# Local cross-attention on one core: index of two pairs spread by TensorE, keys ahead of values, another order of the last tiles

### Which function is being tuned?

```python
def rmsnorm(x, gamma):
    ms = jnp.mean(x * x, axis=-1, keepdims=True)
    return x * jax.lax.rsqrt(ms + EPS_RMS) * gamma
# x (1, 2048, 256); ctx (1, 1601, 256); index (1, 2048), drawn from 0..63
# H = 16 heads, hd = 16
q = split(rmsnorm(x_tokens, gamma_q) @ Wq.T)
kn = rmsnorm(ctx, gamma_kv)
k = split(kn @ Wk.T)
v = split(kn @ Wv.T)
mask = (jnp.abs(ctx_pos - ctx_index_per_token[:, :, None]) <= 1)[:, None]
scores = jnp.einsum('bhqd,bhkd->bhqk', q, k) / math.sqrt(hd)
w = jnp.square(jax.nn.relu(scores))
w = jnp.where(mask, w, 0.0)
denom = jnp.maximum(w.sum(-1, keepdims=True), EPS_DEN)
out = jnp.einsum('bhqk,bhkd->bhqd', w / denom, v)
return x_tokens + out @ Wo.T
```

### What was edited?

TensorE spreads the centred index of the first two pairs (four matmuls of a one-hot column of `shift` against `off_centre`) into `ps_k`; VectorE makes the first pair's one-hot from it before it fills its part of the key table, and GpSimd makes the second pair's from a copy by ScalarE. ScalarE, not GpSimd, scales `wq`. The index transfer of the first two pairs is issued only in the far branch. The second tile of the first pair's keys is picked into `ps_v`. All five queues are written out in a new order in which keys run ahead of values; values, the second part of the index and the residuals are loaded later. GpSimd adds all three neighbours (two adds) for pairs 0 to 4 and 6, so that these are turned by one transpose per block; pairs 5 and 7 are turned by three. The last four tiles go in the order (6,0), (7,0), (6,1), (7,1), and the first two of them are stored from ScalarE's queue.

```diff
-    POOLED = PAIRS - 2
+    TURNED_THRICE = (LAST - 2, LAST)
+        LATE = ((LAST - 1, 0), (LAST, 0), (LAST - 1, 1), (LAST, 1))
-        late_y = [ps_v[:, 2 * BANK:2 * BANK + D], ps_qy[:, 1], ps_k[:, 0:D], ps_k[:, 2 * BANK:2 * BANK + D]]
+        late_y = [ps_v[:, 2 * BANK:2 * BANK + D], ps_k[:, 0:D], ps_k[:, BANK:BANK + D], ps_k[:, 2 * BANK:2 * BANK + D]]
+        spread = (ps_k[:, 2 * BANK:2 * BANK + PAIR], ps_k[:, BANK:BANK + PAIR])
+        first_keys = (ps_k[:, 0:ND], ps_v[:, 0:ND])
...
# SyncE: order of the loads
             load_x_t(0)
-            sp.dma_start(index_all[:, 0:FIRST], ...)
             load_x_t(1)
             sp.dma_start(index_all[:, FIRST:EARLY], ...)
+            load_x_t(2)
+            load_x(0)
+            sp.dma_start(index_all[:, EARLY:T], ...)
             sp.dma_start(wkv[:, :, D:2 * D], ...)
-            load_x(0)
-            load_x_t(2)
-            sp.dma_start(index_all[:, EARLY:T], ...)
+            load_x_t(3)
             load_x(1)
             sp.dma_start(wo[:], ...)
-            load_x_t(3)
             load_x(2)
             load_x(3)
...
# ScalarE
+            act.wait_ge(in_q, 16)
+            for c in range(C):
+                nc.scalar.activation(wq[:, c], wq[:, c], ACT.Copy, scale=gq[:, c]).then_inc(wq_ready, 1)
             act.wait_ge(rescale_ready, 1)
             round_rows(0, rescale, k_table, 0)
+            act.wait_ge(index_spread, 1)
+            nc.scalar.activation(second_index, spread[1], ACT.Copy).then_inc(second_index_copied, 1)
+            fill_table(table, 0, k_table, 0, (0, 2))
...
# VectorE
             split_rows(0, rescale, k_table, 0)
+            dve.wait_ge(key_centred, 1)
+            dve.wait_ge(index_spread, 1)
+            nc.vector.tensor_scalar(onehot[:, 0:PAIR], spread[0], key_off_centre[:, 0:1], None,
+                                    ALU.is_equal).then_inc(onehot_ready, 1)
             fill_table(table, 0, k_table, 0)
-            dve.wait_ge(key_ready, 2)
-            dve.wait_ge(in_index_first, 16)
-            nc.vector.tensor_scalar(onehot[:, 0:PAIR], index_all[:, 0:PAIR], key[:, 0:1], None,
-                                    ALU.is_equal).then_inc(onehot_ready, 1)
...
+            sum_heads(0)
+            multiply_keys(1)
+            sum_weights(0)
+            sum_heads(1)
+            invert_total(0)
+            multiply_keys(2)
+            sum_weights(1)
+            sum_heads(2)
+            invert_total(1)
+            multiply_keys(3)
+            sum_weights(2)
+            sum_heads(3)
+            weigh_pair(0)
+            invert_total(2)
+            multiply_keys(4)
+            sum_weights(3)
+            weigh_pair(1)
+            sum_heads(4)
+            invert_total(3)
+            weigh_pair(2)
...
+            weigh_late(6, 0)
+            invert_total(7)
+            weigh_late(6, 1)
+            weigh_late(7, 0)
+            weigh_late(7, 1)
...
# GpSimd
-                nc.gpsimd.tensor_tensor(w[:, :, 0], w[:, :, 0], w[:, :, 1], ALU.add).then_inc(summed, 1)
+                nc.gpsimd.tensor_tensor(w[:, :, 0], w[:, :, 0], w[:, :, 1], ALU.add).then_inc(half_summed, 1)
+
+            def sum_third(p):
+                w = wv[:, p % 2].rearrange(by_pair, a=2, j=NEIGHBOURS)
+                pool.wait_ge(half_summed, p + 1)
+                nc.gpsimd.tensor_tensor(w[:, :, 0], w[:, :, 0], w[:, :, 2], ALU.add).then_inc(summed, 1)
...
+            sum_two(3)
+            sum_third(3)
+            bound_pair(5)
+            sum_two(4)
+            normalise(5)
+            sum_third(4)
+            add_x(1)
+            add_x(2)
+            bound_pair(6)
+            normalise(6)
+            bound_pair(7)
+            sum_two_late(0)
+            normalise(7)
+            sum_third_late(0)
+            sum_two_late(1)
+            sum_third_late(1)
+            add_x(3)
+            add_x(4)
+            add_x(5)
...
# TensorE
-                parts = (0, 2) if p < POOLED else range(NEIGHBOURS)
+                count = NEIGHBOURS if p in TURNED_THRICE else 1
...
-            stay_awake(4)
+            stay_awake(3)
...
-            stay_awake(3)
-            pe.wait_ge(shift_ready, 2)
+            spread_index()
...
-            pe.wait_ge(first_multiplied, 1)
-            pick_tile(ps_k, onehot, table, 0, 1).then_inc(k_picked, 1)
+            pick_second(onehot, table).then_inc(k_picked, 1)
             project_q(1)
             pick_keys(1)
+            project_q(2)
             pe.wait_ge(in_v, 16)
             project_rows(cx_g, 1, v_table)
             pick_keys(2)
+            project_q(3)
...
+            pick_values(3)
+            project_out(0, 7)
+            pick_keys(6)
+            turn(2)
+            project_out(1, 7)
+            pick_values(4)
+            project_out(2, 7)
+            pick_keys(7)
+            turn(3)
+            pick_values(5)
+            project_out(3, 7)
+            turn(4)
+            pick_values(6)
+            turn(5)
+            project_out(4, 7)
+            pick_values(7)
+            project_out(5, 7)
```

More of the change, by code:

```diff
@@ L317, in _, with store_late @@
             load_x_t(4)
-            for p in range(LAST - 1):
-                store(p)
[L320 to L326, removed]
+            def store_late(i):
+                p, a = LATE[i]
+                sp.wait_ge(late_finished, i + 1)
+                sp.dma_start(y_tiles[:, 2 * p + a], xs[:, 2 * p + a]).then_inc(stored, 16)
+            for p in range(LAST - 2):
+                store(p)
+            store_late(2)
+            store(LAST - 2)
+            store_late(3)
+            sp.wait_ge(stored, 16 * (PAIRS + 2))
         @block.scalar
@@ L418, in weigh, with copy_turned_late @@
                 nc.scalar.activation(weight[:, p % 2], positive[:], ACT.Square).then_inc(weighed, 1)
-            act.wait_ge(first_q_ready, 1)
-            nc.scalar.activation(q[:, 0, 0], ps_qy[:, 0], ACT.Copy).then_inc(first_q_copied, 1)
             act.wait_ge(q_ready, 1)
             nc.scalar.activation(q[:, 0, 1], second_q, ACT.Copy).then_inc(q_copied, 1)
-            squares(0)
             copy_q(1)
             weigh(0)
+            squares(0)
+            copy_q(2)
             round_rows(1, rescale, v_table, 0)
             nc.scalar.activation(scaled_v, centre[1], ACT.Copy, scale=rescale[:]).then_inc(scaled_v_ready, 1)
-            copy_q(2)
             squares(1)
+            weigh(1)
+            copy_q(3)
+            squares(2)
             fill_table(table, 1, v_table, 0, range(NEIGHBOURS))
-            copy_q(3)
-            weigh(1)
-            squares(2)
             weigh(2)
+            squares(3)
             copy_q(4)
+            copy_q(5)
+            weigh(3)
+            squares(4)
             copy_turned(0)
[L438 to L449, removed]
+            copy_q(6)
+            weigh(4)
+            squares(5)
+            copy_q(7)
+            copy_turned(1)
+            copy_y(0)
+            weigh(5)
+            copy_turned(2)
+            squares(6)
+            copy_y(1)
+            squares(7)
+            copy_y(2)
+            copy_turned(3)
+            copy_turned(4)
+            weigh(6)
+            copy_y(3)
+            weigh(7)
+            copy_turned(5)
+            copy_y(4)
+            def copy_turned_late(i):
+                p, a = LATE[i]
                 act.wait_ge(late_turned, i + 1)
@@ L452, in _ @@
                 nc.scalar.activation(o_t[:, p % 2, :, a * P:(a + 1) * P], late_t[i], ACT.Copy).then_inc(late_turned_copied, 1)
+            copy_turned_late(0)
+            copy_turned_late(1)
+            copy_y(5)
+            copy_turned_late(2)
+            copy_turned_late(3)
+            for i in (0, 1):
+                p, a = LATE[i]
+                act.wait_ge(late_finished, i + 1)
+                act.dma_start(y_tiles[:, 2 * p + a], xs[:, 2 * p + a]).then_inc(stored, 16)
         @block.vector
@@ L553, in _, with join_far_keys, join_far_values @@
                 dve.wait_ge(far_added, 1 + 2 * PAIRS * (BLOCKS - 1))
-            def join_far(k, v):
+            def join_far_keys(p):
                 with dve.If(is_beyond > 0):
[L558 to L566, removed]
+                    dve.wait_ge(k_picked, p + 1)
+                    nc.vector.tensor_tensor(ps_k[:], ps_k[:], far_k[:, p], ALU.add).then_inc(far_k_joined, 1)
+                    dve.wait_ge(far_k_joined, p)
+            def join_far_values(p):
+                with dve.If(is_beyond > 0):
+                    dve.wait_ge(v_picked, p + 1)
+                    ps = values_bank(p)
+                    nc.vector.tensor_tensor(ps[:], ps[:], far_v[:, p], ALU.add).then_inc(far_v_joined, 1)
+                    dve.wait_ge(far_v_joined, p + 1)
             def join_first(a, picked):
@@ L572, in join_first @@
                     dve.wait_ge(picked, 1)
-                    nc.vector.tensor_tensor(ps_k[:, at], ps_k[:, at], far_k[:, 0, at], ALU.add).then_inc(far_first_joined, 1)
```

(159 more changed lines are left out.)

51 lines of the change are left out of this document (35 added, 16 removed).

### What does the profiler show before the change?

How to read it: one execution, slowest core, us unless ns; L and a number is a source line. 1 busy time by engine, 2 the same in 40 slices (tenths; PEclk the granted TensorE clock), 3 DMA queues, 4 the chain that set the end, 5 groups by cost and what they waited for, 6 DMA issues and landing times.

```text
span 67.2 us, 1038 instructions
## 1 busy us (share of the span) xinstructions
PE 59.4 (88%) x307; PEld 46.7 (70%) x307; DVE 49.7 (74%) x60; ACT 29.7 (44%) x86; POOL 33.3 (49%) x61
## 2 busy tenths in 40 slices
PE   4999976899599994799999999999999998989940
PEld 3573753788398872586888787878788887868920
DVE  4150444595999599999999999979995999392240
ACT  0920352457463910853365608363836655052200
POOL 4505058210789329095676397159418964560000
PEclk9999999999999999999999999999999999999999
DMA  0599799999999200000040004002100400403252
GB/s 0 127 339 156 213 346 383 394 361 364 366 352 332 73 4 0 0 0 0 0 156 0 0 1 165 0 0 91 70 0 0 155 1 0 156 5 134 76 189 79
DMA packets 7383, 8.55 MB, mean 127 GB/s; under 512 B 704, under 2 KB 6096, under 8 KB 7376
## 3 DMA queue, kind: packets, MB, share of 16 engines
q1 hardware_dynamic: 7200, 8.43, 38.1%
q10 hardware_dynamic: 176, 0.04, 0.3%
HBM read 6.37 MB, written 2.10 MB: 126 GB/s over the span
## 4 chain that ended last, share of the span: by engine, by line
PE 57%; DVE 17%; DMA 9%; issue 7%; SPq 3%; ACT 2%; DVEq 1%; ACTq 0%
PE ps_qy L858 18%; PE ps_qy L813 11%; DMA index_all<-index_row 9%; PE ps_k L801 8%; PE ps_t L844 6%; PE ps_v L801 6%; DVE wv L619 5%; DVE score L597 4%; DVE prod L589 3%; DVE prod L581 3%; PE ps_k L858 3%; PE ps_v L844 2%; PE ps_v L858 2%; PE ps_v L785 1%; SPq L292 1%
## 5 line engine op out<-in xcount | busy, mean ns | idle before, releaser
L813 PE MATMUL ps_qy<-wq,xt 128*128 128x256 f32 x60 | 14.5, 383 | 0.3
L597 DVE TENSOR_REDUCE score<-prod 128x96 f32<-128x1536 f32 x8 | 13.6, 1706 | 0.1
L858 PE MATMUL ps_qy<-wo,o_t 128*128 128x256 f32 x52 | 12.8, 387 | 0.0
L813 PEld LDWEIGHTS ps_qy<-wq,xt 128*128 128x128 f32 x60 | 11.0, 190 | 2.5 <-issue 1.1
L581 DVE TENSOR_TENSOR prod<-ps_k,q 128x1536 f32<-128x1536 f32 x7 | 12.3, 1757 | 0.3
L619 DVE TENSOR_TENSOR wv<-ps_v,weight_n 128x1536 f32<-128x1536 f32 (+1 forms) x8 | 12.3, 1548 | 0.0
L801 PE MATMUL ps_k<-table,onehot 128*128 128x512 f32 (+1 forms) x36 | 9.4, 377 | 2.0 <-DVE prod L589 0.9
L740 POOL TENSOR_TENSOR xs<-xs,y_sb 128x512 f32<-128x512 f32 x6 | 7.6, 1273 | 6.8 <-ACT y_sb L409 6.8
L858 PEld LDWEIGHTS ps_qy<-wo,o_t 128*128 128x128 f32 x52 | 9.4, 190 | 2.2 <-ACT o_t L404 1.2
L844 PE MATMUL ps_t<-ident,wv 128*128 128x128 f32 x60 | 7.9, 273 | 1.0 <-POOL wv L736 1.0
L801 PEld LDWEIGHTS ps_k<-table,onehot 128*128 128x128 f32 x36 | 5.9, 188 | 3.9 <-DVE prod L589 1.3
(11 more groups left out here) (71 smaller groups left out, 61.4 us busy)
## 6 DMA issues: line engine op xcount, KB each, us to landing
xs<-x SPq DMA_DIRECT2D x4, 512.0 KB, 10.1
y<-xs SPq DMA_DIRECT2D x7, 256.0 KB, 2.1
xt<-x_t SPq DMA_DIRECT2D x3, 512.0 KB, 9.9
wkv<-wkv_t SPq DMA_DIRECT2D x2, 256.0 KB, 4.8
xt<-x_t SPq DMA_DIRECT2D x2, 256.0 KB, 4.7
index_all<-index_row SPq DMA_DIRECT2D x2, 256.0 KB, 6.0
index_all<-index_row SPq DMA_DIRECT2D x1, 512.0 KB, 9.0
wq<-wq_t SPq DMA_DIRECT2D x1, 256.0 KB, 3.3
```

What stands on the lines that cost most here:

```text
L597: nc.vector.tensor_reduce(score[:, p % 2], prod[:].rearrange("p (n d) -> p n d", d=HD), AX_X, ALU.add).then_inc(scored, 1)
L813: last = nc.tensor.matmul(to, xt[:, c, at + a * P:at + (a + 1) * P], wq[:, c], start=c == 0, stop=c == C - 1)
L858: last = nc.tensor.matmul(to, o_t[:, p % 2, c, a * P:(a + 1) * P], wo[:, c], start=c == 0, stop=c == C - 1)
```

### How long did it take before?

| what | value |
|---|---|
| time, median of 3 | 68.35 us (68.11 to 68.67) |
| profiled execution, its own time | 69.09 us |
| its span in the trace | 67.2 us |
| TensorE (PE) busy | 59.4 us, 88% of the span |
| VectorE (DVE) busy | 49.7 us, 74% |
| GpSimd (POOL) busy | 33.3 us, 49% |
| ScalarE (ACT) busy | 29.7 us, 44% |
| chain that ended last | PE 57%, DVE 17%, DMA 9%, issue 7% |

### What happened to the run time?

The edit saved 5.0% of the run time.

The kernel after took 65.22 us (median of four, 64.58 to 66.93) beside 68.47 us before (now a median of four too, 68.11 to 68.67): 3.25 us less. The ratio is 0.950, with a 95% interval of 0.941 to 0.959. Medians here are over all executions of a kernel, ratios only over those that no disturbance lengthened, so the two can differ by some tenths of a microsecond.

The account below looks back on a forecast made before the run. TensorE and VectorE, both nearly full, were taken to bound the kernel. VectorE's waits falling 4.5 us, less 1.3 and 0.7 us given back, made 2.5 us, within what TensorE is spared: 65.8 us, range 64.0 to 67.7 us.

Parts of the forecast that it names:

- the relief: TensorE's transposes: GpSimd adds all three neighbours in six of eight pairs, so 72 become 48, worth 2.6 to 3.1 us.
- What bounds the kernel: Steady stage, 27.7 us: TensorE busy 26.71 and VectorE 26.47, so both must lose work or waiting.
- The sum: VectorE's waits: 4.5 us less, minus 1.3 and 0.7 us given back, makes 2.5 us, just inside what TensorE is spared.
- the first key products: VectorE's wait of 2.2 us for its first two key products: 1.4 us comes off.
- the waits for weights from ScalarE: VectorE's waits of 2.5 us for weights made by ScalarE: 2.3 us comes off.
- the inverses: VectorE's waits of 1.2 us around the inverses: the last term, called the rest, takes 0.8 us off.
- The earlier one-hot: At the start: one-hot before the key table is filled, without the index transfer; no size of its own given.
- What is given back: Pair 6's two half-pair adds between values and turn cost 1.3 us; evenly loaded engines lose about 0.7 us more.
- friction: TensorE and VectorE, evenly loaded, should lose about 0.7 us to each other in the new order.
- The way to the other side: GpSimd's queue: normalisations behind long adds cost VectorE about 0.6 us in six pairs; slower tail, 69.0 us; slower-by-over-1% chance 0.07.

### Why was the prediction right on the time, and which steps were not?

Here "the relief" means the 24 transposes that TensorE no longer does because GpSimd adds the third neighbour. The prediction was 65.8 us (64.0 to 67.7) and faster by over 1% with 0.82; measured were 65.22 us after 68.47 us, ratio 0.950. Taken one by one:

- **What bounds the kernel: right.** It said that TensorE and VectorE are both nearly full, so that both must lose work or waiting. With TensorE's 24 transposes put back alone, the new kernel took 67.94 us (0.982 of before instead of 0.950). With these transposes taken out alone of the old kernel, it took 69.57 us (1.0105), and with GpSimd's added add moved behind the normalisation either 69.6 us or, where TensorE kept its full clock, 67.1 to 68.0 us (0.981). Neither half brings the whole gain: at best 1.2 us for the new order with the new start, and 1.3 us for the relief in the old order.

- **The main cause** of the measured time is TensorE's relief, which the new order lets through in full and without a drop of its clock (1.00 in all four executions, to 0.1%). The relief is worth 2.2 us by the ratios (0.982 less 0.950, of 68.85 us) and 1.8 us in the traces, where VectorE falls behind from 1.52 to 3.32 us once the transposes are back. The prediction had it at 2.6 to 3.1 us, as a ceiling; by the traces the term was too large, by the ratios, uncertain by 0.8 us, that is open. The order and the start together, without the relief, are worth 1.2 us (0.982). With the 1.3 us of the relief in the old order that makes 2.5 us; that the whole is worth more than its two parts, 3.4 us by the ratio, is likely but within the intervals.

- **The sum was built on one engine's waits that were in part the other's.** It took, of VectorE's waits, 1.4 us off the first key products, 2.3 us off the waits for weights from ScalarE, 0.8 us off the inverses, 4.5 us in all. These waits fell by 0.7, 2.1 and 0.6 us, 3.4 us in all. The second term was right, and in the first the wait for the second key product, 0.71 us, went as forecast, while the wait for the first one stayed (1.47 and 1.46 us). But most of what was called waiting for ScalarE was TensorE. In the old kernel ScalarE copies an output projection (`copy_y`) before it makes the weights, and at 44.25 and 50.55 us it made them right behind a copy that had waited 1.15 us for TensorE; a copy of queries at 21.78 us did the same. These three make 1.86 of the 2.5 us. One of them:

```profile
43.75 0.60 ACT L409 ACTIVATE y_sb<-ps_qy 128x512 f32<-128x512 f32 x1 [1.15 <-PE ps_qy L858]
44.25 0.27 ACT L415 ACTIVATE positive<-score 128x96 f32<-128x96 f32 x1
...
44.87 0.26 DVE L604 TENSOR_REDUCE total<-weight 128x32 f32<-128x96 f32 x1 [0.42 <-ACT weight L418]
```

  With the transposes back, the new order too had three waits of VectorE that TensorE set, of 0.54, 0.69 and 0.49 us: 1.7 of the 3.4 us returned. The terms for TensorE and VectorE are in good part one gain, seen twice.

- **The earlier one-hot: overrated.** With the index taken by DMA again the kernel took 65.78 us, ratio 0.953 beside 0.950, about 0.2 us. The 1.29 us between the two profiled executions is mostly not the one-hot's: with the DMA the first product came at 10.20 us in the new order, against 9.68 us without and 10.97 us in the old kernel, and in the two kernels of the old order with a third add, whose start is the old one, it came at 10.47 and 10.72 us. And VectorE's first inverse then waits for a GpSimd one-hot whose index transfer landed anywhere from 13.7 to 15.5 us in the traces of the new order, which hides the start.

- **What is given back: mis-sized.** The prediction charged 1.3 us for the two half-pair adds between the values of pair 6 and its turn, and 0.7 us for friction. The tail from the last value product to the last add grew by 0.36 us only (4.66 to 5.02 us), while VectorE weighed the last tile of pair 6 and the values of pair 7 beside GpSimd's half adds (52.34 to 55.16 us beside 52.24 to 55.49 us). After the last add the end took 0.51 us more (2.11 to 2.62 us); stores of several pairs now come together there, which is argued and was not tried. That is 0.9 us instead of 2.0 us.

- **Why the time came out all the same: in part luck.** The waits were overrated by 1.1 us (3.4 us fell, not 4.5) and the loss by 1.1 us (0.9, not 2.0), so the two errors cancel, and 3.4 less 0.9 is the 2.5 us of the forecast. The two traces have 1.9 us more: the start, 1.29 us earlier, and 0.6 us of smaller gaps. Of this, 1.2 us come only from the choice of executions (69.09 us, longer than the median before, and 64.58 us, shorter than the median after); the rest, about 0.7 us, is what the medians gained beyond the forecast (3.25 against 2.5 us).

- **The way to the other side.** The prediction feared that a long add ahead of a normalisation in GpSimd's queue would make VectorE wait, with 69.0 us. (Six waits of 0.6 us on top of 65.8 us would be 69.4 us; how 69.0 us was added up is not said.) In the new order VectorE never waited for a normalisation. It did when the third add was put into the old order: four new waits of 0.45 to 0.47 us, and 69.57 us. But moving that add behind the normalisation left executions of 69.6 us. What they had in common was TensorE's clock. In both traces of the old order with the third add the first turn waited 2.34 us, and the granted clock fell to 0.50 late in this wait (27.4 us, the turn beginning at 27.69) or just behind it (28.0 us, the turn beginning at 27.91). Three executions without the drop took 67.1 to 68.0 us. This was not in the prediction at all.

Why the order matters is thus shown on one side only: in the old order the turn that waits for GpSimd is the next thing in TensorE's queue, and the longer wait comes with idle time and, in seven of ten executions, a fallen clock. In the new order keys, queries and values of other pairs stand in between; the page shows no idle time in front of the transposes of the new kernel (0.0 us; 1.3 us in front of their weight loads), and no execution of it lost clock. Which single move of the order does it was not tried. The Trainium skill, page "TensorE: Matmul & The Clock Gate", section "HAM oscillation — how this bites in real kernels", says that a wait between groups of matmuls can make the next group start at half clock; the rows of the old order with the third add agree (2.34 us of idling, then a turn at 0.50).

### What carries over to other kernels?

Where two engines are both nearly full, their waits are one loop: follow an apparent wait for a third engine back through that engine's queue before it is counted as a gain of its own. Work moved from a full engine to an idle one pays in full only if the full engine need not stand still for the result; whether other work stands in its queue in between is read from the queue order, not from the busy shares. And read a moved part both ways, out of the new kernel and into the old one: here the loss of the same 24 transposes saved 2.2 us in the new order, 1.3 us in the old one with a full clock, and with a fallen clock the kernel was 0.7 to 0.9 us slower than before.

### What did the runs show of the hardware?

- In both traces in which TensorE waited 2.34 us for its first turn, the granted clock went to 0.50 (1.2 GHz), at 27.4 us in one and at 28.0 us in the other, and was back at 1.00 by 31.0 and 31.6 us. A mean clock of 0.975, the sign of this drop, came in all four executions with GpSimd's third add ahead of the normalisation, in three of six with it behind, and in one of 14 of the old kernel, whose trace has a wait of 0.99 us at this place. So one program can take 67.1 to 68.0 us or 69.6 us. What decides between the two was not found.
- GpSimd's busy time rose by 6.6 us (33.3 to 39.9 us), all of it elementwise adds beside VectorE, and VectorE's long instructions hardly changed: the key product took 1757 ns on average before and 1738 ns after, the full value product 1748 and 1737 ns, and only the head sum got 1.5% longer, from 1706 to 1732 ns. The Trainium skill, "GPSIMD Engine Reference", section "Key points", says that GpSimd shares its SBUF interfaces with VectorE and contends with VectorE instructions that have two SBUF inputs; the products here read one operand from PSUM, and their rows agree with it. No run here has two large SBUF operands on VectorE.
- The same index transfer (512 KB) let GpSimd start its one-hot at 13.74, 15.05, 15.26 and 15.51 us in four traces of the new order. The first and the third of them, both without an index transfer for the first pairs, are 1.5 us apart, so the difference is not the change's.
